# Cross-attention over 32 pairs: the low part of x and cn ahead of the scalars on GpSimd, the high part ahead of attnT on ScalarE

### What does this kernel compute?

```python
def _cma(x1, x2, ...):                 # once with audio, once with video
    x1n = _ln(x1, ln1_g, ln1_b)
    x2n = _ln(x2, ln2_g, ln2_b)
    q = x1n @ Wq + bq                  # 256 -> 256
    k = x2n @ Wk + bk                  # 128 -> 256
    v = x2n @ Wv + bv
    attn = softmax(einsum('bqe,bke->bqk', q, k) * e ** (-0.5))
    return einsum('bqk,bke->bqe', attn, v) @ Wo + bo

output = out_a + out_v + text
residual = output
return _ln(output, ln_g, ln_b) @ fc_W + fc_b + residual
```

### What was edited?

In settled periods GpSimd's order becomes cn of t+3, xT_lo of t+1, the chain of scalars, attn of t; ScalarE takes xT_hi of t+1 ahead of attnT. Other periods keep their order, and no operation is added or taken away.

```diff
@@ GpSimd
             def period(t):
                 chains = ahead(t, 3, SCALARS_AHEAD)
+                if settled(t):
+                    if is_pair(t + 3):
+                        normalise_c(t + 3)
+                    x_low(t + 1)
+                    scalars(chains[0], t)
+                    if t < PAIRS - 1:
+                        normalise_attn(t)
+                    return
                 if t == 0:
                     normalise_attn(t)
                 scalars(chains[0], t)
                 if t == 1:
                     normalise_attn(t)
-                if x_turned(t + 1):
-                    x_low(t + 1)
                 if is_pair(t + 3):
                     normalise_c(t + 3)
                 if 2 <= t < PAIRS - 1:
@@ ScalarE
                 if settled(t):
+                    x_high(t + 1)
                     take_attnT(t, v)
-                    x_high(t + 1)
                     if is_pair(t + 3):
                         normalise_x(t + 3)
                     ac_high(t, v)
```

### Where does the old version spend its time?

One profiled execution on the slowest core, in us unless ns is written; L12 is line 12 of the kernel. 1 busy time (PEld: TensorE's weight loads), 2 busy tenths in 40 slices (PEclk: granted clock), 3 DMA queues, 4 the chain that ended last, 5 costly groups with the idle time before them and its releaser, 6 DMA issues.

```text
span 266.9 us, 6558 instructions
## 1 busy us (share of the span) xinstructions
PE 249.6 (94%) x2046; PEld 239.8 (90%) x2046; DVE 219.7 (82%) x415; ACT 201.9 (76%) x566; POOL 194.3 (73%) x348
## 2 busy tenths in 40 slices
PE   7899989999999999999999999999999999999994
PEld 7886879999998999999999999999999999999983
DVE  3596879998999888888988888889988886865783
ACT  2767877889977777788777777897777777977640
POOL 1698896679677788888787887898787888755240
PEclk9999999999999999999999999999999999999999
DMA  6984456466678988787778878878889645452104
GB/s 179 332 241 134 120 170 207 124 174 184 198 239 253 307 265 264 228 254 237 241 235 247 271 226 256 243 238 228 243 233 269 205 158 191 166 162 81 41 22 137
DMA packets 61573, 54.73 MB, mean 205 GB/s; under 512 B 4705, under 2 KB 58721, under 8 KB 61538
## 3 DMA queue, kind: packets, MB, share of 16 engines
q1 hardware_dynamic: 61538, 54.30, 66.7%
HBM read 32.26 MB, written 22.02 MB: 203 GB/s over the span
## 4 chain that ended last, share of the span: by engine, by line
PE 68%; POOL 13%; DVE 6%; SPq 3%; DMA 3%; issue 3%; ACT 2%; DVEq 0%; POOLq 0%; ACTq 0%
POOL xT_lo L412 9%; PE bank_ac L1084 9%; PE bank_s L1047 9%; PE banks_xu L1016 7%; PE bank_y L1030 5%; PE bank_pT L938 5%; PE bank_y L1025 5%; PE bank_y L1026 5%; PE bank_f L979 5%; PE bank_f L991 5%; PE bank_f L978 5%; PE bank_cT L961 4%; DMA raw<-in_fside 2%; PE banks_xu L1003 1%; PE banks_xu L1004 1%
## 5 line engine op out<-in xcount | busy, mean ns | idle before, releaser
L396 POOL TENSOR_SCALAR cn<-raw,rstd,offset 128x128 f32<-128x128 f32 x128 | 56.5, 459 | 0.8
L383 POOL TENSOR_TENSOR rstd<-var_eps,minus_half 128x8 f32<-128x8 f32 (+2 forms) x37 | 54.3, 1469 | 2.9
L529 ACT ACTIVATE exps<-bank_s,neg_max 128x128 f32<-128x128 f32 x128 | 45.4, 379 | 1.4 <-DVE neg_max L684 1.4
L404 POOL TENSOR_TENSOR attn<-exps,inv_sum 128x512 f32<-128x512 f32 x31 | 32.4, 1046 | 15.5 <-DVE inv_sum L700 15.5
L501 ACT ACTIVATE attnT<-bank_pT 128x512 f32<-128x512 f32 x32 | 19.1, 596 | 32.1 <-PE bank_pT L938 31.9
L544 ACT ACTIVATE yn<-y,offset,rstd 128x256 f32<-128x256 f32 x63 | 35.3, 629 | 2.0 <-POOL offset L387 2.0
L516 ACT ACTIVATE xn<-x_ring,offset,rstd 128x256 f32<-128x256 f32 x64 | 34.7, 593 | 1.6 <-POOL offset L387 1.6
L751 DVE TENSOR_TENSOR y<-bank_y,x_ring 128x512 f32<-128x512 f32 x31 | 21.4, 689 | 16.8 <-PE bank_y L1030 16.3
L1003 PE MATMUL banks_xu<-xT_hi,m_hi 128*128 128x256 f32 x128 | 34.9, 302 | 0.1
L376 POOL TENSOR_TENSOR var_eps<-stats,counts_eps 128x8 f32<-128x8 f32 (+2 forms) x37 | 7.5, 204 | 37.5 <-DVE stats L760 29.8
L1084 PE MATMUL bank_ac<-attnT,cn 128*128 128x128 f32 x256 | 34.0, 276 | 0.4 <-ACT attnT L501 0.4
(11 more groups left out here) (148 smaller groups left out, 704.4 us busy)
## 6 DMA issues: line engine op xcount, KB each, us to landing
scratch<-turned SPq DMA_DIRECT2D x22, 512.0 KB, 3.0
mixed<-scratch SPq DMA_DIRECT2D x88, 128.0 KB, 3.5
x_ring<-in_x SPq DMA_DIRECT2D x32, 256.0 KB, 3.4
out<-result SPq DMA_DIRECT2D x31, 256.0 KB, 3.6
raw<-in_ctx SPq DMA_DIRECT2D x32, 128.0 KB, 3.4
raw<-in_fside SPq DMA_DIRECT2D x32, 128.0 KB, 3.6
scratch<-turned SPq DMA_DIRECT2D x8, 256.0 KB, 2.7
mixed<-scratch SPq DMA_DIRECT2D x32, 64.0 KB, 2.5
```

What stands on the lines that cost most here:

```text
L383: pool.tensor_tensor(rstd[:, r, cols], var_eps[:, w, cols], minus_half[:, cols], ALU.pow).then_inc(rstd_done, 1)
L396: last = pool.tensor_scalar(cn[:, p % CN_RING, a, b, :], raw[:, p % RAW_RING, a, b, :], rstd[:, r, i:i + 1], offset[:, r, i:i + 1], ALU.mu ...
L529: last = act.activation(exps[:, w, i, :], bank_s[:, i * P:(i + 1) * P], ACT.Exp, bias=neg_max[:, w, i:i + 1], accum_out=exp_sum[:, w, i:i ...
```

### How long did it take before?

| What | Value |
|---|---|
| Median of 3 runs | 268.94 us |
| The profiled execution's own time | 268.67 us |
| Its span | 266.9 us |
| PE busy / PE weight loads busy | 249.6 us (94%) / 239.8 us (90%) |
| DVE / ACT / POOL busy | 219.7 (82%) / 201.9 (76%) / 194.3 us (73%) |
| Granted TensorE clock, every slice | 0.9 or more of full speed |
| Chain that ended last | PE 68%, POOL 13%, DVE 6% |

### What did the forecast say?

TensorE was taken to bound settled periods 9 to 30, with one hole per period waiting for xT_lo: 268.9 - 12.0 = 256.9 us, plus 0.9 us for narrow margins and the first settled period, gives 257.8 us, range 256.0 to 262.5.

### Faster or slower?

Run time went down by 4.6%.

The changed kernel took 256.63 us (median of four runs, 255.22 to 258.19), beside 268.87 us for the kernel before: a ratio of 0.954, with a 95% interval of 0.948 to 0.961, so 12.2 us less. The profiled execution took 255.22 us with a span of 253.4 us, 13.5 us less than the span of before.

The account below looks back on a forecast made before the run.

Parts of the forecast that it names:

- The wait as the thing to remove: TensorE, settled periods 9 to 30: one hole per period, low-part products waiting for xT_lo, 12.0 us in all.
- The size: Whole kernel: 268.9 us less the 12.0 us wait, 0.55 us in each of 22 periods, plus 0.9 us, gives 257.8 us.
- 0.9 us of loss: Added to 256.9 us for the narrow margins and for the first settled period, which has to find its order.
- Choosing the weight loads' wait over the matmuls': TensorE's low-part products: 12.0 us taken over 8.1 us, because the matmul ends are modelled with their drain.
- How the wait arises: GpSimd: xT_lo is made behind the 2.4 us chain of scalars; cn takes the chain's place, so xT_lo runs earlier.
- Counting along a fixed period: Rival for cn, chain, xT_lo on GpSimd: xT_lo ends 0.6 us later, period 8.2 us, about 281 us; no chance given.
- ScalarE's move as a condition: ScalarE: xT_lo needs xT_hi by 151.5, so it is made at about 149.7 to 150.3, in idle time before attnT.
- The forecast of 1.2 us: GpSimd to TensorE: xT_lo done about 152.8, wanted near 154.0, so 1.2 us to spare.
- cn in front: GpSimd: cn, with scalars from the period before, starts when attn is done, about 149.7, and takes 1.74 us.
- The tight spots: At a 7.0 us period attn ends some 0.3 us before its transposes want it; VectorE's idle time shrinks to about 0.25 us.
- The forecast's way to 271 us: ScalarE: xT_hi waits for mixed from scratch, holding up attnT, exponentials and attn; 0.1 us a period lost beyond today's gives 271 us.

### Why was the prediction right?

**The main cause.** In the kernel before, one loop set the settled period at 7.57 us: low-part products, projection, y, statistics of y, chain of scalars, xT_lo, low-part products. GpSimd's program held xT_lo behind a chain that needs y's statistics, though xT_lo doesn't need the chain. The change takes xT_lo out from behind it, and the period falls to 6.88 us. TensorE had 19 such holes, and over them the two profiled executions drift apart by 13.2 us; with 0.7 us from before the first settled period and 0.4 us lost behind the last, this makes the 13.5 us by which their spans differ. The strongest evidence is a kernel with the order of before on both engines whose chain leaves out y's two columns (yn then takes x's scalars, so y's own normalisation is missing): nothing in it waits for y's statistics ahead of xT_lo, and it took 255.66 us at a period of 6.88 us, though its chain still stands ahead of xT_lo. From the other side, with the order after but xT_lo put back behind the chain, the kernel took 273.97 us: that order is what the gain hangs on. There cn stands ahead of the chain, which hardly waits for y any more, so this run shows the price of the order and not y's part in it.

**The wait as the thing to remove: right.** The forecast took the wait of the low-part products for xT_lo to be TensorE's one hole in a settled period. It was: the row of 12.0 us is gone, and between 85 and 235 us TensorE's matmuls are left with one wait of 0.3 us.

**The size: right in sum, by terms that were each off.** The forecast took 22 periods at 0.55 us, 12.0 us in all, and added 0.9 us of loss for 257.8 us. The traces show 19 holes at 0.69 us, 13.2 us with rounding, and of the loss 0.4 us, behind the settled periods; the first settled period was 0.2 us shorter than before. The 12.0 us had been read as a total, so its division by 22 did no harm, but the total was 1.2 us short; the 0.9 us was a guess. Both made the forecast gain, 11.1 us, smaller than the measured 12.2 us. In periods 28, 29 and 30 of the kernel before there was no hole: there the chain has two columns instead of eight, and its power takes 0.7 instead of 1.64 us, so the loop is an estimated 7.57 - 0.94 = 6.63 us, shorter than TensorE's own work of 6.88 us. This too speaks for the loop, as the chain stood ahead of xT_lo and waited for y in these periods as well. The median gain, 12.2 us, lies below the 13.5 us of the profiled pair, as the profiled execution was the fastest of the changed kernel's four. These spread over 3 us, from 255.22 us at a mean granted clock of 1.000 to 258.19 us at 0.990; what lowers the clock in some is open.

**Choosing the weight loads' wait over the matmuls' (12.0 against 8.1 us): right, and still a little short.** These are the weight loads around the hole, before and after:

```profile
153.83 0.19 PEld L1004 LDWEIGHTS banks_xu<-xT_hi,m_lo 128*128 128x128 f32 x1
154.63 0.53 PEld L1016 LDWEIGHTS banks_xu<-xT_lo,m_hi 128*128 128x128 f32 x4 [0.61 <-POOL xT_lo L412]
```

```profile
153.82 0.19 PEld L1010 LDWEIGHTS banks_xu<-xT_hi,m_lo 128*128 128x128 f32 x1
153.95 0.54 PEld L1022 LDWEIGHTS banks_xu<-xT_lo,m_hi 128*128 128x128 f32 x4
```

From the start of the last high-part load to that of the first low-part one it was 0.80 us and is 0.13 us: 0.67 us, nearly the whole loss of 0.69 us. The row of 12.0 us holds 0.63 us per hole, since it counts from the end of the last load, while undisturbed loads start every 0.12 us and overlap. The matmul starts give 0.56 us (153.95 to 154.63 before, 153.94 to 154.06 after), of which their row showed 0.40 us, since the modelled drain of the last matmul covers the rest. The Trainium skill, "Trainium Kernel Development and Optimization", section Performance Expectations, calls matmul busy time a bad metric for how close a kernel is to its roofline and the weight loads' busy share a good one. The trace agrees: time in which no matmul was busy fell by 7.5 us (266.9 - 249.6 to 253.4 - 243.6), that of the weight loads by 11.2 us (27.1 to 15.9), the span by 13.5 us.

**How the wait arises: missed.** The forecast's sum came near because it took the measured wait and not its own account of it. That account described the hole as the chain's 2.4 us standing in front of xT_lo and counted with GpSimd's order along a fixed period. It didn't ask why GpSimd, which made TensorE wait, was itself idle for 1.1 us per period (21.6 us over 20 waits for y's statistics between 90 and 240 us). That idle time was the mark of the loop. Counting along a fixed period, the order cn, chain, xT_lo would have cost 0.6 us per period more than before and some 281 us; it cost 0.18 us per period (7.75 against 7.57) and ran in 273.97 us, with a single period of 10.46 us among them.

**ScalarE's move as a condition: missed.** The forecast had xT_lo needing xT_hi by 151.5 and so leaned on ScalarE's new order. With GpSimd's order alone the kernel took 256.36 us, as fast as with both; with ScalarE's alone 268.67 us, as slow as before (ratio 0.9989, 0.9977 to 1.0001). xT_hi behind attnT is later, yet xT_lo still ends 0.48 us before TensorE takes it up; with the move it is 0.82 us. The forecast of 1.2 us had let xT_hi start at 149.7 and cn with attn of a 7.57 us period; in the shorter one ScalarE starts it at 150.25 and GpSimd starts cn at 150.24.

**cn in front: right, and its share now known.** With xT_lo first and cn behind the chain, and ScalarE's move kept, the kernel took 259.21 us. GpSimd then idled 0.5 to 0.6 us for xT_hi, cn pushed attn past the moment when inv_sum was there, and the period was 6.98 us in the mean. cn's place is worth 2.6 us, against the 9.7 us of xT_lo going ahead of the chain.

**The tight spots held.** attn ends at 150.25 and its transposes start at 150.46: 0.2 us, where 0.3 had been forecast (its own rows and its period of 7.0 us give 0.4). VectorE's idle time shrank to 0.1 us (156.01 to 156.14), where 0.25 had been forecast. The forecast's way to 271 us, xT_hi held up by the transfers back from scratch, did not open: xT_hi waited for one 4 times between 85 and 235 us, 1.6 us in all.

### What carries over to other kernels?

When the bound engine waits for a helper engine that itself idles in the same period, don't sum the holes along a fixed schedule: follow the links forward from the late operation until they come back to it. If that loop, not any engine's work, sets the period, take out of it the link that is only an order of a program, and expect the period to fall to the next limit, here TensorE's own 6.88 us, which the whole change, GpSimd's order alone and the kernel without the wait for y all reached. Fill the helper's head of period with work that needs nothing from that period (here cn), and test each half of a two-engine reorder alone: one of them may carry all of it.

### What did the runs show of the hardware?

- After a wait for its weights, TensorE's first matmul takes longer. The four low-part matmuls gave way to the next one after 0.58 us when they had waited (154.63 to 155.21), and after 0.47 us when they hadn't (154.06 to 154.53). The 0.11 us lies in the first of the four, which took 0.38 us instead of 0.28. xT_lo is what these products load as weights: before, the first load started together with its matmul, at 154.63; in the undisturbed stream it started 0.11 us ahead (153.95 against 154.06). The four loads themselves took the same time to the next one in both (154.63 to 155.10, 153.95 to 154.42: 0.47 us), so the stop counted by the starts of the loads, 0.67 us, already contains this excess. The Trainium skill, "TensorE: Matmul & The Clock Gate", section Step-by-step: what each phase is for, says that back to back the drain of one matmul hides under the next, and that a matmul on its own can't hide it; these rows show the lost lead of the weight load, as long as the excess, and no run here shows a share of the drain in it.
- GpSimd's power on 128 partitions goes by its columns: 0.70 us for two, 1.33 us for six (chain without y), 1.64 us for eight, near 0.16 us a column, while addition, multiplication and subtraction of the same tiles took 0.2 us each at any of these widths, but for one subtraction of 0.62 us at two columns.
